# A graph-attention layer with LayerNorm on eight cores: x in four loads over two DMA queues, a later table load, and row sums moved behind the scaled rows

## The diff under test

x comes in four loads of 256 KB where it came in two of 512 KB. Loads 0 and 2 go on SyncE's queue, 1 and 3 on ScalarE's; ScalarE's queue also takes adjacency chunk 1. ScalarE's order changes: `edges(1)` comes after the exponentials and the ratio, `edges` 2 goes between the two first casts, and the load of the square-root table goes from before chunk 6 to after chunk 11. The operand of `top_row` comes through a small matmul into PSUM, and is multiplied by one tensor_scalar. GpSimd sums two quarters of x ahead of `g`, and does the other two and the tree behind it. TensorE adds the mean rows after block 30 instead of 12, and the checks after block 30 instead of 29. The general path is rewritten to be shorter, and its input `adj_rows` (8 MB per core, read by that path alone) is dropped.

```diff
-XH = 2
+XH = 4
-ACT_ORDER = [("ratio", 0), ("edges", 2), ("high", (0, 0)), ("high", (0, 1)), ("edges", 3), ("s", 0), ("edges", 4),
-             ("high", (1, 0)), ("high", (1, 1)), ("edges", 5), ("high", (2, 0)), ("high", (2, 1)), ("root", 0), ("edges", 6),
-             ("high", (3, 0)), ("high", (3, 1)), ("edges", 7), ("edges", 8), ("edges", 9), ("edges", 10), ("edges", 11)]
+ACT_ORDER = [("ratio", 0), ("edges", 1), ("high", (0, 0)), ("edges", 2), ("high", (0, 1)), ("edges", 3), ("s", 0),
+             ("edges", 4), ("high", (1, 0)), ("high", (1, 1)), ("edges", 5), ("high", (2, 0)), ("high", (2, 1)),
+             ("edges", 6), ("high", (3, 0)), ("high", (3, 1)), ("edges", 7), ("edges", 8), ("edges", 9), ("edges", 10),
+             ("edges", 11), ("root", 0)]
+EARLY_SUMS = 2
-MEAN_AT = 12
-CHECKS_AT = 29
+MEAN_AT = 30
+CHECKS_AT = 30
...
+        def load_x(eng, h):
+            part = slice(h * (NB // XH), (h + 1) * (NB // XH))
+            eng.dma_start(xs[:, part, :], x_all[h]).then_inc(x_loaded[h], 16)
...
         def _(sp):
-            for h in range(XH):
-                half = slice(h * (NB // XH), (h + 1) * (NB // XH))
-                sp.dma_start(xs[:, half, :], x_all[h]).then_inc(x_loaded[h], 16)
-            for c in range(len(CHUNKS)):
+            for h in range(0, XH, 2):
+                load_x(sp, h)
+            load_chunk(sp, 0, adj_loaded[0])
+            for c in range(2, len(CHUNKS)):
+                load_chunk(sp, c, adj_loaded[c])
...
         def _(pe):
+            pe.wait_ge(turns_ready, 3)
+            nc.tensor.matmul(p_turns, ident[0:2, 0:2], turns[:, :], start=True, stop=True).then_inc(turns_copied, 1)
...
         def _(act):
             act.dma_start(a_row[:, :], a.rearrange("n o -> o n")).then_inc(a_loaded, 16)
+            for h in range(1, XH, 2):
+                load_x(act, h)
+            load_chunk(act, 1, adj_loaded[1])
...
-            squares(0)
-            squares(1)
+            for h in range(XH):
+                squares(h)
             edges(0)
-            edges(1)
...
-            nc.vector.scalar_tensor_tensor(out=top_row[:, :], in0=turns[:, :], scalar=top_col[:, :], in1=ones[0:2, 0:4],
-                                           op0=ALU.mult, op1=ALU.mult).then_inc(top_step, 1)
+            dve.wait_ge(turns_copied, 1)
+            nc.vector.tensor_scalar(top_row[:, :], p_turns, top_col[:, :], None, ALU.mult).then_inc(top_step, 1)
...
+            for h in range(EARLY_SUMS):
+                sum_quarter(h)
+            # the scale and low steps of g, in G_ORDER, stand here now
+            for h in range(EARLY_SUMS, XH):
+                sum_quarter(h)
             pool.wait_ge(x_summed, XH)
             # the tree of sums into mean_rows, as before
```

More of the change, by code:

```diff
@@ L77, with gat_layernorm @@
 ROW_STEP = {step: n + 1 for n, step in enumerate(x for x in ROW_ORDER if x[0] not in ("sum", "add", "res"))}
-def gat_layernorm(nc, x_all, adj_t, a, adj_rows, out):
+def gat_layernorm(nc, x_all, adj_t, a, out):
     NB, D = x_all.shape[0] * x_all.shape[2], x_all.shape[3]
     N = P * NB
-    HALF = N // 2
-    R = adj_rows.shape[0]
+    R = adj_t.shape[0] // N
     T = R // P
@@ L150, in gat_layernorm @@
         res = sb("res", [P, T, D], F32)
[L153 to L159, removed]
+        scratch = word.bitcast(F32).rearrange("p b i -> p (b i)")
+        g_score, g_mask = (scratch[:, k * (NB // XQ) * R:(k + 1) * (NB // XQ) * R].rearrange("p (b i) -> p b i", i=R)
+                           for k in range(2))
+        g_diag = scratch[:, 0:R]
+        g_turned = scratch[0:W, R:2 * R]
+        g_x = g32[:, 0, :, :]
+        g_max = sb("g_max", [P, R], F32)
+        g_row = sb("g_row", [P, 6, T], F32)
+        g_y = sb("g_y", [P, 3, T, D], F32)
         gres = sb("gres", [P, T, D], F32)
@@ L167, in gat_layernorm @@
         p_stats = early[0:2, 1, 0:P]
+        p_turns = early[0:2, 1, P:P + 4]
         p_top = early[:, 2, 0:4]
@@ L172, in gat_layernorm @@
         p_a2_dve = acc[:, 0, 0:D]
+        gp_max = acc[:, 1, :].rearrange("p (t k) -> p t k", t=T)
+        gp_spread = early[:, 1, :]
+        gp_sums = acc[0:W, 0, :]
+        gp_rows = acc[:, 2, 0:T * W].rearrange("p (t w) -> p t w", t=T)
         x_loaded = [sem(f"x_loaded{h}") for h in range(XH)]
@@ L184, in gat_layernorm @@
         turns_ready = sem("turns_ready")
+        turns_copied = sem("turns_copied")
         xa_ready = [sem(f"xa_ready{q}") for q in range(XQ)]
@@ L222, in gat_layernorm @@
         res_stored = sem("res_stored")
[L223 to L227, removed]
         gen_loaded = sem("gen_loaded")
@@ L230, in gat_layernorm @@
         gen_masked = sem("gen_masked")
+        gen_max_turned = sem("gen_max_turned")
+        gen_diag_ready = sem("gen_diag_ready")
+        gen_spread = sem("gen_spread")
+        gen_shifted = sem("gen_shifted")
+        gen_x_ready = sem("gen_x_ready")
         gen_weights = sem("gen_weights")
+        gen_summed = sem("gen_summed")
+        gen_copied = sem("gen_copied")
         gen_turned = sem("gen_turned")
-        gen_copied = sem("gen_copied")
-        gen_summed = sem("gen_summed")
         gen_var = sem("gen_var")
@@ L263, in chunk_blocks, with load_chunk @@
             return slice(FIRST[c], FIRST[c + 1])
+        def load_x(eng, h):
+            part = slice(h * (NB // XH), (h + 1) * (NB // XH))
+            eng.dma_start(xs[:, part, :], x_all[h]).then_inc(x_loaded[h], 16)
+        def load_chunk(eng, c, done):
+            eng.dma_start(adj[:, chunk_blocks(c), :], adj_t[FIRST[c] * P * R:FIRST[c + 1] * P * R]
+                          .rearrange("(p b i) -> p b i", p=P, i=R)).then_inc(done, 16)
         @block.sync
         def _(sp):
-            for h in range(XH):
-                half = slice(h * (NB // XH), (h + 1) * (NB // XH))
-                sp.dma_start(xs[:, half, :], x_all[h]).then_inc(x_loaded[h], 16)
-            for c in range(len(CHUNKS)):
-                sp.dma_start(adj[:, chunk_blocks(c), :], adj_t[FIRST[c] * P * R:FIRST[c + 1] * P * R]
-                             .rearrange("(p b i) -> p b i", p=P, i=R)).then_inc(adj_loaded[c], 16)
+            for h in range(0, XH, 2):
[3 more added lines that the diff above has]
+                load_chunk(sp, c, adj_loaded[c])
             sp.wait_ge(flag_ready, 1)
@@ L281, in _ @@
             with sp.If(is_general > 0):
[L282 to L289, removed]
+                sp.wait_ge(products_done, T)
+                for c in range(len(CHUNKS)):
+                    load_chunk(sp, c, gen_loaded)
                 sp.wait_ge(gen_res, T)
@@ L349, in _ @@
             with general(pe):
[L350 to L360, removed]
@@ L361, in _ @@
-                pe.wait_ge(gen_copied_d, 2 * (N // BANK))
-                weights = ge.rearrange("p (j b) -> p b j", b=NB)
-                for t in range(T):
[L364 to L378, removed]
+                pe.wait_ge(gen_masked, 1)
@@ new lines, in _ @@
+                for t in range(T):
+                    last = nc.tensor.transpose(gp_max[:, t, :], g_max[:, t * P:(t + 1) * P], ident[:, :])
+                last.then_inc(gen_max_turned, 1)
+                pe.wait_ge(gen_diag_ready, T)
+                nc.tensor.matmul(gp_spread, ones[:, :], g_diag, start=True, stop=True).then_inc(gen_spread, 1)
+                pe.wait_ge(gen_x_ready, 2)
+                pe.wait_ge(gen_weights, 1)
+                for b in range(NB):
+                    last = nc.tensor.matmul(gp_sums, g_x[:, b, :], code[:, b, :], start=(b == 0), stop=(b == NB - 1))
@@ L381, in _ @@
+                last.then_inc(gen_summed, 1)
+                pe.wait_ge(gen_copied, 1)
+                for t in range(T):
+                    last = nc.tensor.transpose(gp_rows[:, t, :], g_turned[:, t * P:(t + 1) * P], ident[0:W, 0:W])
+                last.then_inc(gen_turned, 1)
         @block.scalar
@@ L405, in squares @@
                 act.wait_ge(x_loaded[h], 16)
-                nc.scalar.activation(x_squares[:, h * (NB // 2) * D:(h + 1) * (NB // 2) * D],
-                                     xs[:, h * (NB // 2):(h + 1) * (NB // 2), :].rearrange("p b d -> p (b d)"),
+                nc.scalar.activation(x_squares[:, h * (NB // XH) * D:(h + 1) * (NB // XH) * D],
+                                     xs[:, h * (NB // XH):(h + 1) * (NB // XH), :].rearrange("p b d -> p (b d)"),
                                      ACT.Square, accum_out=sums_sq[:, h:h + 1]).then_inc(squares_ready, 1)
@@ L458, in _ @@
             with general(act):
[L459 to L464, removed]
+                act.wait_ge(gen_shifted, 1)
+                nc.scalar.activation(code[:, :, :], code[:, :, :], ACT.Exp).then_inc(gen_weights, 1)
+                act.wait_ge(gen_var, 1)
+                nc.scalar.activation(g_row[:, 3, :], g_row[:, 2, :], ACT.Sqrt).then_inc(gen_dev, 1)
         @block.vector
@@ L504, in _ @@
             dve.wait_ge(top_step, 1)
-            dve.wait_ge(turns_ready, 5)
-            dve.wait_ge(consts_ready, 2)
```

(98 more changed lines are left out.)

## The program it belongs to

```python
# x: (4096, 64) f32, adj: (4096, 4096) int32 of 0 and 1 (0.2% ones), a: (128, 1)
src = x @ a[:64, 0]
dst = x @ a[64:, 0]
e = src[:, None] + dst[None, :]
e = where(e > 0, e, 0.01 * e)          # LeakyReLU
e = where(adj > 0, e, -9e15)
y = x + softmax(e, axis=1) @ x
out = (y - mean(y)) / sqrt(var(y) + 1e-5)   # over the 64 columns
```

## The kernel as it stood

| what | before |
|---|---|
| median of 3 runs | 49.86 us (49.54 to 50.52) |
| the profiled execution's own time | 50.29 us |
| its span, slowest core (all: 47.2 to 48.0) | 48.0 us |
| PE / DVE / ACT / POOL busy | 27.6 / 33.1 / 29.1 / 34.2 us |
| DMA read | 9.44 MB |

### Its profile

One profiled execution on the slowest core, in us unless ns is written; L12 is line 12 of the kernel. 1 busy time (PEld: TensorE's weight loads), 2 busy tenths in 40 slices (PEclk: granted clock), 3 DMA queues, 4 the chain that ended last, 5 costly groups with the idle time before them and its releaser, 6 DMA issues.

```text
span 48.0 us, 836 instructions; the slowest of 8 cores (47.2 to 48.0 us)
## 1 busy us (share of the span) xinstructions
PE 27.6 (57%) x289; PEld 22.3 (46%) x289; DVE 33.1 (69%) x71; ACT 29.1 (60%) x45; POOL 34.2 (71%) x52
## 2 busy tenths in 40 slices
PE   0280359706990000399996999998989999000000
PEld 0240314004990000399995999995766677000000
DVE  0000397995929994929969906989999996799700
ACT  0950049900289989699999999975996001424700
POOL 3999999999984999999999999997200000486000
PEclk9999999999999999999999999999999999999655
DMA  0399779694899999999989999965300000000030
GB/s 0 55 303 242 198 184 300 246 232 160 300 392 416 382 355 348 327 355 321 348 314 321 293 259 310 304 263 213 128 3 14 0 0 0 0 20 0 20 105 4
DMA packets 2168, 9.65 MB, mean 201 GB/s; under 512 B 241, under 2 KB 370, under 8 KB 1522
## 3 DMA queue, kind: packets, MB, share of 16 engines
q1 hardware_dynamic: 2160, 9.57, 64.6%
q10 hardware_dynamic: 2, 0.00, 0.0%
HBM read 9.44 MB, written 0.13 MB: 199 GB/s over the span
## 4 chain that ended last, share of the span: by engine, by line
DMA 53%; SPq 13%; PE 10%; DVE 6%; ACT 6%; issue 3%; POOL 2%; ACTq 1%; DVEq 0%
DMA adj<-adj_t 53%; SPq L272 11%; PE acc L325 6%; ACT word L390 4%; PE acc L328 3%; SPq L270 2%; DVE adj L472 2%; DVE both L525 1%; POOL total L257 1%; DVE mean_var L543 1%; DVE z L534 1%; ACT res L455 1%; DVE z_stats L539 1%; POOL eps_den L696 1%; ACT below L443 1%
## 5 line engine op out<-in xcount | busy, mean ns | idle before, releaser
L472 DVE SCALAR_TENSOR_TENSOR adj<-early,nd,word 128x512 f32<-128x512 f32 x32 | 21.8, 744 | 4.9 <-ACT word L390 4.7
L325 PE MATMUL acc<-g,adj 128*128 128x130 f16 x128 | 18.3, 236 | 6.5 <-POOL g L640 6.0
L390 ACT ACTIVATE word<-adj 128x1024 uint8<-128x1024 int32 (+2 forms) x12 | 15.7, 1336 | 5.1 <-DMA adj<-adj_t 5.1
L328 PE MATMUL acc<-g,adj 128*128 128x130 f16 x128 | 18.2, 235 | 0.0
L325 PEld LDWEIGHTS acc<-g,adj 128*128 128x128 fp8e4 x128 | 13.3, 106 | 8.7 <-issue 6.2
L328 PEld LDWEIGHTS acc<-g,adj 128*128 128x128 fp8e4 x128 | 13.6, 106 | 0.0
L640 POOL TENSOR_TENSOR g<-g 128x520 f16<-128x520 f32 x8 | 8.9, 1140 | 0.0
L671 POOL TENSOR_TENSOR g<-xs,g 128x512 f32<-128x512 f32 x8 | 8.3, 1062 | 0.6 <-ACT g L418 0.6
L252 POOL MEMSET word<- 128x2048 f32 x4 | 7.0, 1794 | 0.0
L484 DVE TENSOR_TENSOR x_a<-xs,acc 128x512 f32<-128x512 f32 x4 | 2.6, 684 | 5.9 <-DMA xs<-x_all 5.9
L257 POOL TENSOR_TENSOR total<-both 128x65 f32<-128x65 f32 x3 | 0.9, 295 | 7.4 <-DVE both L525 7.4
(11 more groups left out here) (65 smaller groups left out, 29.1 us busy)
## 6 DMA issues: line engine op xcount, KB each, us to landing
adj<-adj_t SPq DMA_DIRECT2D x5, 1024.0 KB, 20.0
adj<-adj_t SPq DMA_DIRECT2D x5, 512.0 KB, 12.6
xs<-x_all SPq DMA_DIRECT2D x2, 512.0 KB, 6.0
adj<-adj_t SPq DMA_DIRECT2D x2, 256.0 KB, 26.2
out<-res SPq DMA_DIRECT2D x1, 128.0 KB, 2.2
a_row<-a ACTq DMA_DIRECT2D x1, 0.5 KB
```

The lines of the kernel that those rows point to most:

```text
L325: nc.tensor.matmul(acc[:, t, 0:2 * W], lanes[:, b, ABOVE_LANE, rows], g[:, 0, b, :, :].rearrange("p h w -> p (h w)"), start=(b == 0), stop ...
L328: return nc.tensor.matmul(acc[:, t, 2 * W:4 * W], lanes[:, b, BELOW_LANE, rows], g[:, 1, b, :, :].rearrange("p h w -> p (h w)"), start=Fal ...
L390: nc.scalar.activation(edge[:, chunk_blocks(c), :], adj[:, chunk_blocks(c), :], ACT.Sign)\
L472: nc.vector.scalar_tensor_tensor(out=code[:, b, :], in0=p_srep, scalar=nd[:, b:b + 1], in1=word[:, b, :], op0=ALU.is_gt, op1=ALU.add).then ...
```

## Expected

Two nearly level bounds were seen in the second half: VectorE's codes after the table wait, and the adjacency's chunk 8. The sum was 49.86 - 1.4 (codes' end) + 0.8 (mean rows) = 49.2 us, 8 in 10 between 47.9 and 50.7.

## Timing with the edit

The kernel now needs 1.8% more time.

The changed kernel took 50.79 us (median of 4 runs, 50.53 to 51.01) against 50.08 us before: ratio 1.018, interval 1.013 to 1.023. The profiled execution took 51.01 us, its slowest core (core 0) spanned 49.1 us, the others 46.5 to 49.0. Ratios are formed from undisturbed runs alone, so they can differ a little from a ratio of the medians; two experiments had too few such runs for one.

The account below looks back on a forecast made before the run.

Parts of the forecast that it names:

- an earlier `g` gives only slack: GpSimd's sums leave the path to `g`: `g` and first products some 1.5 us sooner, no gain counted since TensorE was not the limit.
- loads side by side only bring chunk 8: Two queues start x and the first adjacency chunks together; counted only as chunk 8 landing an estimated 1.3 us earlier.
- two queues land chunk 8 some 1.3 us sooner: Adjacency loads, where DMA moved only 188 to 260 GB/s: chunk 8 1.3 us earlier, codes' end 1.3 to 1.5 us earlier.
- the table's 1.5 us come off VectorE's bound: Square-root table ahead of chunk 6 on ScalarE: moving it takes about 1.5 us off VectorE, only as far as chunk 8 lands earlier.
- the mean rows cost 0.8 us: Eight f32 matmuls on TensorE after block 30, 1.06 us, ahead of the last block's products: some 0.8 us open on the end.
- the rest stays as it is: After the last products: the tail is unchanged, and the general path isn't run; no time counted.
- The way to the other side: Loads not sped, chunk 8 lands as before, its wait swallows the table's time, mean rows add 0.8 us: 50.7 us; no separate chance.

## Afterwards

### Why the prediction was wrong

**The outcome and its main cause.** A gain of 0.7 us was forecast (49.2 us), and the kernel lost: 50.79 us, ratio 1.018. Two parts of the change did it, about equally. The mean rows, added behind block 30 instead of block 12, put 0.96 us between the last code and the tail on every core; with the sums and mean rows put back alone, the ratio to before fell from 1.018 to 0.997. And the second DMA queue let adjacency bytes in among x, whose late landing used up all that the table's move and the earlier adjacency had won. With x and chunk 1 both back on one queue as well, the ratio fell on to 0.972, 48.99 us, so the two queues cost some 2.5%. Only both moves together did that: with x alone put back the ratio went from 0.997 to 0.990, not clear of noise, since chunk 1 then ran beside x; moving chunk 1 too made the other 1.8%, with everything else alike.

**The step that failed: that an earlier `g` gives only slack, and that loads side by side only bring chunk 8.** The sum had no term for x. It took 1.3 to 1.5 us off the last code for the table and for chunk 8, and nothing for the start of `g`, because TensorE was not the limit. But TensorE is not `g`'s only reader in time: ScalarE casts each quarter of `g` and takes the next chunk only behind the casts, and VectorE's codes wait for ScalarE's chunks. So the last code went with the start of `g` even in the kernel before: on five of its eight cores it ended 24.03 or 24.04 us behind that start, and in the changed kernel 23.41 to 23.43 us on all eight. Ahead of `g` the way is as rigid: 5.0 us from the last piece of x through VectorE's pair, the maximum and TensorE to the copy of `top`, and 24.04 us from there to the last code, on all cores of the changed kernel. Once x is last, whatever delays x delays the end by as much. From the slowest core of before to the slowest after, the last piece of x was taken 2.80 us later, `g` started at 16.83 us instead of 15.60, where it had been forecast 1.5 us sooner, and the last code ended at 40.24 us as before, where it had been forecast 1.4 us sooner. That the sums were out of `g`'s way was worth nothing there: GpSimd stood idle for 5.99 us ahead of `g`, more than the sums take, and had stood 0.62 us even on the slowest core of before.

**That two queues land chunk 8 some 1.3 us sooner.** This came true, in the one trace of each kernel: it landed at 31.4 us on the slowest core of the changed kernel, at 32.9 on the slowest of before, and ScalarE no longer waited for it there. Over the eight cores it landed at 29.9 to 31.4 us with the two queues, and at 30.9 to 32.0 in the run with all loads on one queue. The reason given, a stretch in which the DMA moved only 188 to 260 GB/s, held for the core that was slowest before more than for the rest: from 2 to 12 us it moved 2.62 MB after and 2.29 before, while the core that was slowest after moved 2.57 and 2.55, and the mean of all cores rose only from 2.65 to 2.73 MB. What chunk 8 got, x paid for. Behind one queue x had stood alone in front; on two, x's last quarter shared the 16 DMA engines with chunks 0, 2 and on, and chunk 0 landed ahead of it on all eight cores (8.0 to 10.1 us, x's last quarter 8.6 to 11.2). VectorE took it at 8.75 to 11.25 us over the cores where it had taken the second half at 6.87 to 8.39, and with all loads on one queue at 8.23 to 8.84. The Trainium skill, page "DMA: Bandwidth & Descriptors", states in "Issuing engines are not separate DMA queues" that DMAs of all issuing engines interleave on the same 16 DMA engines, and that a second issuer saves issue time only; in "Queues, rings and completion order" it says that each DMA engine goes round its queues packet by packet. By that rule x on two queues yields its place to whatever is issued beside it, and these runs agree: moving a single 512 KB chunk from ScalarE's queue to SyncE's brought the start of VectorE's work on x's last quarter, over eight cores, from 9.32 to 10.83 down to 8.23 to 8.84 us.

**That the table's 1.5 us come off VectorE's bound.** The direction was right, and the size only where a chunk was waited for too. From the start of `g` to the last code the slowest core took 23.41 us instead of 24.64, 1.23 us less, its wait for chunk 8 included; that is near the 1.4 us of the sum, and the later start of `g` took back just as much. On the cores whose end no chunk held up the same stretch shrank from 24.03 us to 23.4, by 0.6 us. ScalarE reaches chunk 7 only behind its last two casts, and those wait for GpSimd's last scaled rows, so the table's slot was mostly handed to that wait. With the table moved alone, chunk 7 started 1.0 us sooner on one core, and ScalarE then waited 2.33 us for chunk 8; the kernel took 50.28 us beside 50.14, one execution of four clearly less.

**That the mean rows cost 0.8 us.** Right, with 0.96 us measured (four instructions of the kernel, eight records in the trace): 1.34 us from the last code to the first copy of the lower plane, and 0.38 us where they stand after block 12.

**That the rest stays as it is.** Nearly. Two terms were missed. The quarter loads shorten the way from the last piece of x to the copy of `top` from 6.1 us (6.4 on the slowest core, where a code stood in front of the copy) to 5.0 us, since one pair of VectorE operations follows instead of two. And the stretch from the issue of the store to the end of the core's span fell from a mean of 3.04 us (2.53 to 3.69) to 2.52 us (2.47 to 2.65). It stood at 3.16 us in the kernel with only the table moved, which keeps the long general path, and at a mean of 2.1 to 2.5 us in all kernels with the short one. That points to the shorter program, but no run changed the general path alone, so it stays open.

**The way to the other side** that was named, the second queue brings nothing and the mean rows stay, was 50.7 us. The time came out there, 0.1 us above the range, but by luck, since its mechanism is not what happened: chunk 8 landed sooner and was not waited for on the slowest core, x did worse and the tail better than that way assumed.

### What to carry to other kernels

Before loads are spread over queues, ask which of them must be complete first. Here the second queue brought the late chunks sooner and the first data later, and the first data were what everything waited for: such a load belongs in front, with nothing issued beside it. Before a step is called slack, follow all its readers: the engine that looked like the only one was not the limit, and another, in order behind its own part of the same work, was. Work that is taken off an engine's critical stretch has to be put where its reader has slack: behind the second-to-last block of a matmul loop there is none, and 1 us of f32 matmuls goes straight to the end. And where an engine loses a stall, follow its next instructions one by one to see which wait takes the time.

### What had not been expected of the hardware

- VectorE's `top_row`, 2x4 elements with both operands in SBUF, was held until a GpSimd operation ended. In the kernel before, on three cores (3, 2 and 0 in turn, in order of time; the second line of the first two pairs is GpSimd's):

```profile
10.42 1.50 DVE L507 SCALAR_TENSOR_TENSOR top_row<-turns,top_col,ones 2x4 f32<-2x4 f32 x1
11.98 2.06 POOL L663 TENSOR_TENSOR x_sums<-x_sums 128x512 f32<-128x512 f32 x2
...
11.96 1.30 DVE L507 SCALAR_TENSOR_TENSOR top_row<-turns,top_col,ones 2x4 f32<-2x4 f32 x1
11.98 2.07 POOL L663 TENSOR_TENSOR x_sums<-x_sums 128x512 f32<-128x512 f32 x2
...
11.90 0.21 DVE L507 SCALAR_TENSOR_TENSOR top_row<-turns,top_col,ones 2x4 f32<-2x4 f32 x1
```

  Started inside GpSimd's first two sums (9.43 to 11.91 us), it ended at 11.92, with the second of them; started beside the next one (11.98 to 13.24), it ended at 13.26; started at 11.90, between them, it took 0.21 us. In the changed form, a tensor_scalar whose one tensor comes from PSUM, it took 0.21 us on every core in each kernel that has it, also inside a GpSimd sum (10.90 to 11.11 us inside one from 10.81 to 11.52, core 4 with all loads on one queue). The operation and the place of its operand changed together, so which of the two frees it is not shown. The Trainium skill, page "Advanced Engine Details and Errata", section "GPSIMD Details", says that GpSimd shares a read and a write interface with VectorE and conflicts with VectorE instructions that have two SBUF inputs; these rows agree. The gain did not reach the end: a group of small matmuls on TensorE (eight records, 1.86 us) stood before the next step, and VectorE waited 1.64 us for it on the slowest core after.
- The load of a table cost 1.28 us and nothing behind it: the load of 36.02 us ended at 37.30, and the next activation started at 37.32. The Trainium skill, page "ScalarE: Activation LUTs", section "What ACT_TABLE_LOAD costs", gives 1283 ns for the load and 1380 ns more of drain for a switch; the first agrees, the second is not seen here, and the measurement decides.
- The time from the issue of the store to the end of the core's span went with the length of a part of the program that is not run, by the 0.5 us told above; no run changed that part alone.
